# Cross-attention and a ternary feed-forward layer: weights in head-group blocks on one queue, and where two transposes are done

**Profiler page.** The page is one execution under the profiler, slowest core; times in us unless marked ns, Lnnn a source line. Parts: engine busy times, 40 slices in busy tenths (PEclk is TensorE's granted clock), DMA queues, the critical chain, the costliest instruction groups (busy, mean ns, idle before and its releaser), DMA issues.

```text
span 791.2 us, 12993 instructions
## 1 busy us (share of the span) xinstructions
PE 750.9 (95%) x4130; PEld 394.8 (50%) x4130; DVE 576.6 (73%) x1226; ACT 493.2 (62%) x675; POOL 200.7 (25%) x319
## 2 busy tenths in 40 slices
PE   3699989999999999999998889999999999999996
PEld 2566546556565655656552334444444444444442
DVE  5479868888888888887866656667667666666672
ACT  2388536666666666656564576666666666766763
POOL 5434535454544545432314200000000000000000
PEclk9799999999999999999999989999999999999999
DMA  9677224353544445345368144454444444544543
GB/s 322 231 248 290 103 68 136 123 156 131 160 124 149 140 133 166 108 133 206 122 213 286 52 115 116 111 121 111 107 109 107 116 119 119 119 114 111 114 103 83
DMA packets 115958, 112.68 MB, mean 142 GB/s; under 512 B 73039, under 2 KB 82255, under 8 KB 115911
## 3 DMA queue, kind: packets, MB, share of 16 engines
q1 hardware_dynamic: 114144, 108.98, 46.6%
q10 hardware_dynamic: 1767, 3.10, 1.1%
HBM read 68.00 MB, written 27.28 MB: 120 GB/s over the span
## 4 chain that ended last, share of the span: by engine, by line
PE 88%; DVE 5%; DMA 2%; ACT 2%; POOL 1%; issue 1%; SPq 0%; ACTq 0%
PE bank L792 14%; PE bank L778 13%; PE bank L780 13%; PE bank L702 12%; PE bank L630 11%; PE bank L617 4%; PE bank L644 4%; PE bank L620 4%; PE bank L676 3%; PE bank L683 3%; DVE part L1087 3%; PE bank L610 2%; DMA x_in<-in_x 2%; PE bank L665 2%; PE bank L648 1%
## 5 line engine op out<-in xcount | busy, mean ns | idle before, releaser
L778 PE MATMUL bank<-w_tern,xq_b 128*128 128x512 bf16 x512 | 196.1, 383 | 0.0
L780 PE MATMUL bank<-w_tern,xq_b 128*128 128x512 bf16 x512 | 195.9, 383 | 0.0
L1225 DVE TENSOR_TENSOR hid<-bank,gate 128x512 f32<-128x512 f32 x128 | 88.1, 688 | 103.4 <-ACT gate L966 103.4
L966 ACT ACTIVATE gate<-bank,s_gu 128x512 f32<-128x512 f32 x128 | 86.8, 678 | 99.7 <-PE bank L780 99.6
L792 PE MATMUL bank<-w_tern,hid_t 128*128 128x512 bf16 x512 | 131.9, 383 | 4.4 <-DMA hid_t<-hid_q 4.4
L702 PE MATMUL bank<-wo_sb,att_t 128*128 128x512 f32 x256 | 120.9, 603 | 1.1 <-DVE att_t L1121 1.1
L879 ACT ACTIVATE probs<-bank 128x512 f32<-128x512 f32 x128 | 66.1, 603 | 83.6 <-PE bank L665 83.6
L1228 DVE TENSOR_REDUCE hmax<-hid 128x1 f32<-128x512 f32 x128 | 87.8, 686 | 4.4
L1087 DVE TRANSPOSE_TENSOR_REDUCE part<-bank 128x16 f32<-128x512 f32 x128 | 80.3, 684 | 8.0 <-PE bank L648 8.0
L792 PEld LDWEIGHTS bank<-w_tern,hid_t 128*128 128x128 bf16 x512 | 50.5, 99 | 66.5 <-DMA hid_t<-hid_q 4.9
L584 POOL TENSOR_TENSOR s_gu<-x_b,w_mean 128x2 f32<-128x2 f32 x32 | 6.2, 195 | 305.1 <-DMA x_b<-x_d 305.1
(11 more groups left out here) (103 smaller groups left out, 1105.3 us busy)
## 6 DMA issues: line engine op xcount, KB each, us to landing
w_abs<-in_w_all SPq DMA_DIRECT2D x24, 512.0 KB, 4.7
w_raw<-in_w_all SPq DMA_DIRECT2D x24, 512.0 KB, 5.0
x_d<-x SPq DMA_DIRECT2D x32, 256.5 KB, 2.8
x_b<-x_d SPq DMA_DIRECT2D x32, 256.5 KB, 2.9
x_in<-in_x SPq DMA_DIRECT2D x32, 256.0 KB, 3.4
x_res<-in_x SPq DMA_DIRECT2D x32, 256.0 KB, 3.4
out_y<-y_out SPq DMA_DIRECT2D x32, 256.0 KB, 2.0
w_d<-w_t SPq DMA_DIRECT2D x24, 256.0 KB, 5.2
```

Source lines behind the costliest of these rows:

```text
L778: nc.tensor.matmul(gates[:], xq_b[:, four, c, :], w_tern[:, unit_place(u), c, :], start=(c == 0), stop=(c == KC - 1))
L780: mm_ = nc.tensor.matmul(ups[:], xq_b[:, four, c, :], w_tern[:, unit_place(FU + u), c, :], start=(c == 0), stop=(c == KC - 1))
L966: nc.scalar.activation(gate[:, u % 2, :], (where or GB[u % 2])[:], ACT.Silu, scale=s_gu[:, four, 0:1])\
L1225: nc.vector.tensor_tensor(hid[:, two, cols], (where or UB[u % 2])[:], gate[:, u % 2, :], ALU.mult)\
```

**Starting point.**

| | before |
|---|---|
| median of 3 runs | 794.01 us |
| profiled execution, its time / span | 793.23 / 791.2 us |
| PE busy | 750.9 us (95%) |
| DVE busy | 576.6 us (73%) |
| ACT busy | 493.2 us (62%) |
| POOL busy | 200.7 us (25%) |
| chain that ended last | PE 88%, DVE 5%, DMA 2%, ACT 2%, POOL 1%, issue 1% |

**Task.**

```python
# x (8, 512, 512), ctx (8, 120, 512), 16 heads of 32, INNER = 2048; float32
x = x + xattn(layernorm(x), ctx, ctx, mask, Wq, bq, Wk, bk, Wv, bv, Wo, bo)
x = x + ffn(layernorm(x), w_gate, w_up, w_down)
# xattn: softmax(q k^T / sqrt(32), masked) v, then @ Wo + bo
def bitlinear(x, w):          # activations to 8 bit per row, weights to -1, 0, 1 by their mean
    sx = 127.0 / clip(max(abs(x), axis=-1), 1e-5);  sw = 1.0 / clip(mean(abs(w)), 1e-5)
    return (clip(round(x * sx), -128, 127) / sx) @ (clip(round(w * sw), -1, 1) / sw).T
def ffn(x, w_gate, w_up, w_down):
    return bitlinear(silu(bitlinear(x, w_gate)) * bitlinear(x, w_up), w_down)
```

**Patch.**

- wq, wk and wv are laid out on the host by head group (KC blocks of 128 x 128 contiguous per partition) and loaded as four blocks each, all on SP's queue in order of use: x, then the first group's blocks, then the rest. bo and wo are loaded in slot 2. The first q projection is issued before the first k and v projections, and its three passes wait separately.
- near, low_half, is_low and sign are computed by DVE from the identity rather than by POOL.
- xq: ACT rounds z and casts it to xq row-major; PE's turn of it is gone, and the load of xq in the feed-forward stage is a transposing DMA. xq of a tile is stored one slot earlier.
- Last hidden tile: gate and up of tile 31 are issued ahead of down of tile 29; the rounded hidden tile is turned by PE into two PSUM banks and copied to hid_t by ACT and DVE, where it was cast and turned by DMA.

```diff
-        wq_hi = sb("wq_hi", [P, KC, D], F32R)
+        wq_hi = sb("wq_hi", [P, G, KC, P], F32R)      # likewise wq_lo, wk_sb, wv_sb
...
 # SP
             def load_tile(t, four):
-                sp.dma_start(xq_b[:, four], xq_d[t.value].rearrange("p (c n) -> p c n", c=KC))\
+                sp.dma_start_transpose(xq_b[:, four], xq_d[t.value])\
                     .then_inc(xq_b_in[four], 16)
...
+            def load_wq(m):
+                sp.dma_start(wq_sb[:, m, :], wq[m].rearrange("p c n -> p (c n)")).then_inc(wq_in[m], 16)
...
             for n in range(4):
                 load_x(n)
+            load_wq(0)
             load_ctx(0)
-            sp.dma_start(wk_sb[:], wk.rearrange("(c p) n -> p c n", p=P)).then_inc(wk_in, 16)
+            load_wk(0)
+            load_wv(0)
+            sp.dma_start(bv_sb[0:SK, :], bv.unsqueeze(0).broadcast_to([SK, D])).then_inc(bv_in, 16)
+            load_wk(1)
+            load_wv(1)
+            load_wq(1)
+            sp.dma_start(neg_in[:].rearrange("p b n -> p (b n)"), mask_row.broadcast_to([P, B * SK])).then_inc(mask_in, 16)
             load_x(4)
             load_x(5)
-            sp.dma_start(wo_sb[:], wo.rearrange("(c p) n -> p c n", p=P)).then_inc(wo_in, 16)
+            load_wq(2)
+            load_wk(2)
+            load_wv(2)
             load_x(6)
             load_ctx(1)
+            load_x(7)
+            load_wq(3)
+            load_wk(3)
+            load_wv(3)
             for n in range(4):
                 load_abs(n)
-            load_x(7)
             def slot(s):
...
+                if s == 2:
+                    sp.dma_start(bo_sb[:], bo.unsqueeze(0).broadcast_to([P, D])).then_inc(bo_in, 16)
+                    sp.dma_start(wo_sb[:], wo.rearrange("(c p) n -> p c n", p=P)).then_inc(wo_in, 16)
...
             def step(t):
-                for half in range(2):
-                    turn_hid(t, half, t.c % 4, t.c % 2)
+                if t.a or t.c < NS - 1:
+                    for half in range(2):
+                        turn_hid(t, half, t.c % 4, t.c % 2)
...
 # PE
-            def turn_xq(t, where=DEN):
-                pe.wait_ge(zr_out, t + 1)
-                halves = z[:, t % 4, :].bitcast(F16)
-                for c in range(KC):
-                    mm_ = nc.tensor.transpose(where[:, c * 64:(c + 1) * 64].bitcast(F16),
-                                              halves[:, 2 * c * P:2 * (c + 1) * P:2], ident16[:])
-                mm_.then_inc(xq_turned, 1)
...
             for n in range(4):
                 turn_x(n, SC[n])
-            pe.wait_ge(wk_in, 16)
-            pe.wait_ge(wv_in, 16)
+            project_q(0, DEN)
             project_kv(0, OX)
+            project_kv(1, PV)
             turn_x(4, PJ)
-            project_kv(1, PV)
-            pe.wait_ge(wq_hi_out, 1)
-            pe.wait_ge(wq_lo_out, 1)
-            project_q(0, DEN)
...
-                if s >= 7:
-                    pe.wait_ge(den_step, (s - 1) * 3 + 1)
-                    turn_xq(s - 7)
...
+            def turn_last(half, where):
+                pe.wait_ge(last_rounded[half], 1)
+                halves = hid[:, (NS - 1) % 2, :].bitcast(F16)
+                for c in range(8):
+                    col = (half * 8 + c) * P
+                    mm_ = nc.tensor.transpose(where[:, c * 64:(c + 1) * 64].bitcast(F16),
+                                              halves[:, 2 * col:2 * (col + P):2], ident16[:])
+                mm_.then_inc(last_turned, 1)
...
+                if peeled == NS - 2:
+                    for u in range(FU):
+                        gate_up(t + 1, u, nxt)
                 for u in range(FU):
-                    if peeled != NS - 1:
+                    if peeled is None or peeled < NS - 2:
                         gate_up(t + 1, u, nxt)
+                    if peeled == NS - 1 and u == 2:
+                        turn_last(0, PJ)
+                        turn_last(1, OX)
                     if peeled != 0:
                         down(t - 1, u, (t.c + 3) % 4, (t.c + 1) % 2)
-                    elif u != 2:
-                        pe.wait_ge(xq_out, 28 + (u + 1) // 2)
-                        turn_xq(28 + (u + 1) // 2)
...
 # ACT
-            def turned_xq(t, where=DEN):
-                act.wait_ge(xq_turned, t + 1)
+            def cast_xq(t):
+                act.wait_ge(zr_out, t + 1)
                 if t >= 2:
                     act.wait_ge(xq_stored[t % 2], (t // 2) * 16)
-                nc.scalar.activation(xq[:, t % 2, :], where[:, 0:256].bitcast(F16), ACT.Identity,
-                                     bias=consts[:, 1:2]).then_inc(xq_out, 1)
+                nc.scalar.activation(xq[:, t % 2, :], z[:, t % 4, :], ACT.Identity, bias=consts[:, 2:3]).then_inc(xq_out, 1)
...
-            nc.scalar.dma_start(wq_sb, wq.rearrange("(c p) n -> p c n", p=P)).then_inc(wq_in, 16)
...
-            act.wait_ge(wq_in, 16)
-            nc.scalar.activation(wq_hi[:], wq_sb, ACT.Identity, scale=DH ** -0.5).then_inc(wq_hi_out, 1)
-            for n in range(4):
+            turned_x(0, SC[0])
+            high_wq(0)
+            for n in range(1, 4):
                 turned_x(n, SC[n])
+            high_wq(1)
...
                 if s >= 6:
                     rounded(s - 6)
-                if s >= 7:
-                    turned_xq(s - 7)
                 if s + 2 < NS:
                     projected_k(s + 2, OX if s >= 5 else PJ)
+                if s >= 6:
+                    cast_xq(s - 6)
```

More of the change, by code:

```diff
@@ L148, in build @@
         region_w = cursor[0]
-        wq_hi = sb("wq_hi", [P, KC, D], F32R)
-        wq_lo = sb("wq_lo", [P, KC, D], F32R)
-        wk_sb = sb("wk_sb", [P, KC, D])
-        wv_sb = sb("wv_sb", [P, KC, D])
+        wq_hi = sb("wq_hi", [P, G, KC, P], F32R)
+        wq_lo = sb("wq_lo", [P, G, KC, P], F32R)
+        wk_sb = sb("wk_sb", [P, G, KC, P])
+        wv_sb = sb("wv_sb", [P, G, KC, P])
         xn_hi = [sb("xn_hi0", [P, KC, S], F32R)]
@@ L254, in sem @@
             return stack.enter_context(nc.semaphore(name))
-        mask_in, bias_in, bvo_in = sem("mask_in"), sem("bias_in"), sem("bvo_in")
-        wq_in, wk_in, wv_in, wo_in = sem("wq_in"), sem("wk_in"), sem("wv_in"), sem("wo_in")
+        mask_in, bias_in, bv_in, bo_in = sem("mask_in"), sem("bias_in"), sem("bv_in"), sem("bo_in")
+        wo_in = sem("wo_in")
+        wq_in = [sem(f"wq_in{m}") for m in range(G)]
+        wk_in = [sem(f"wk_in{m}") for m in range(G)]
+        wv_in = [sem(f"wv_in{m}") for m in range(G)]
         x_loaded = [sem(f"x_loaded{k}") for k in range(4)]
@@ L274, in build @@
         scores, max_turned, max_taken = sem("scores"), sem("max_turned"), sem("max_taken")
-        pv_done, o_proj, xq_turned, w_sum = sem("pv_done"), sem("o_proj"), sem("xq_turned"), sem("w_sum")
+        pv_done, o_proj, w_sum = sem("pv_done"), sem("o_proj"), sem("w_sum")
         gu_done, y_done = sem("gu_done"), sem("y_done")
@@ L288, in build @@
             sem("den_step"), sem("att_out"), sem("x1_out"), sem("ln2_step"), sem("z_step"))
-        setup_dve, pick_out, w_step = sem("setup_dve"), sem("pick_out"), sem("w_step")
+        setup_dve, pick_out, mask_out, w_step = sem("setup_dve"), sem("pick_out"), sem("mask_out"), sem("w_step")
+        last_turned = sem("last_turned")
+        last_rounded = [sem(f"last_rounded{half}") for half in range(2)]
+        last_evac = [sem(f"last_evac{half}") for half in range(2)]
         hid_out, hid_max, h_step, y_out_s = sem("hid_out"), sem("hid_max"), sem("h_step"), sem("y_out_s")
@@ L294, in build @@
             sem("spread_out"), sem("res_out"), sem("rstd2_step"), sem("s_gu_out"))
-        IDENT_DONE, POOL_SETUP = 10, 31
+        IDENT_DONE, POOL_SETUP = 10, 16
         block = stack.enter_context(nc.Block())
@@ L362, in store_y, with load_wk, load_wv @@
                 sp.dma_start(out_tiles[t.value], y_out[:, two, :]).then_inc(y_stored[two], 16)
+            def load_wq(m):
+                sp.dma_start(wq_sb[:, m, :], wq[m].rearrange("p c n -> p (c n)")).then_inc(wq_in[m], 16)
+            def load_wk(m):
+                sp.dma_start(wk_sb[:, m], wk[m]).then_inc(wk_in[m], 16)
+            def load_wv(m):
+                sp.dma_start(wv_sb[:, m], wv[m]).then_inc(wv_in[m], 16)
             for n in range(4):
                 load_x(n)
+            load_wq(0)
             load_ctx(0)
-            sp.dma_start(wk_sb[:], wk.rearrange("(c p) n -> p c n", p=P)).then_inc(wk_in, 16)
+            load_wk(0)
[5 more added lines that the diff above has]
+            sp.dma_start(neg_in[:].rearrange("p b n -> p (b n)"), mask_row.broadcast_to([P, B * SK])).then_inc(mask_in, 16)
             load_x(4)
             load_x(5)
-            sp.dma_start(wo_sb[:], wo.rearrange("(c p) n -> p c n", p=P)).then_inc(wo_in, 16)
+            load_wq(2)
+            load_wk(2)
+            load_wv(2)
             load_x(6)
             load_ctx(1)
+            load_x(7)
+            load_wq(3)
+            load_wk(3)
+            load_wv(3)
```

(172 more changed lines are left out.)

13 lines of the change are left out of this document (1 added, 12 removed).

**After the run.** Faster: a run takes 2.4% less time than it did.

The changed kernel takes 774.92 us (median of 4 runs, 772.96 to 776.55) against 794.17 us, now the median of 4 runs of the kernel before: ratio 0.9757, 95% interval 0.9732 to 0.9781, or 19.25 us less. In a second, later session it took 774.08 us against 793.81 us (ratio 0.9752, 0.9728 to 0.9776), where one execution of the kernel before, at 2769.3 us, is left out as slow. The executions of the changed kernel differ by 3.6 us in the first session, those of the kernel before by 1.2 us. The profiled execution took 776.55 us, its span is 774.7 us.

A forecast was written before the change was run, and what follows sets the result against it. In steady state only TensorE was taken to set the pace; elsewhere the gain is its idle time. Start, slots, transition and tail sum: 794.0 - 13 - 6 - 6 - 4.5 = 764.5 us, range 756 to 777.

The forecast's parts named there:

- Start: Before the first head scores: loading x first brings them from 32.38 to near 18.5 us; 13 us saved and kept.
- Slots: Attention slots: turning xq on TensorE costs 0.24 us a slot in 25 slots; dropping it saves 6.0 us.
- Passage between the stages: From attention to feed-forward: TensorE idles 8.05 us, mostly waiting for xq, and seven turns cost 1.7; 6 us saved.
- End: Last hidden tile: TensorE's turns replace the 4.38 us wait for the transposing DMA and speed the last matmuls; 4.5 us saved.
- The way to slower: Feed-forward loop: xq's turning load delays the hidden tiles' turns, 1.3 us in each of 32 tiles, ending at 806 us; unlikely.

**Why the direction was right and the size 10 us short.**

The kernel became faster by 19.25 us (2.4%), where 29.5 us (764.5) were forecast. Three parts of the change made it so, read from the traces of the two kernels (the changed one as run again in a second session, 774.08 us). The new start gave 7.6 us: the first scores come at 21.46 instead of 32.38 us, and 3.3 are given back in slot 0, the stretch from these scores to the next ones. The turn of xq taken off TensorE gave 6.9 us in the attention slots (12.27 instead of 12.56 us in each of 24 slots). The last tile turned by TensorE gave 4.05 us. With 0.5 us in the passage between the stages (from the scores of the last slot to the first silu of feed-forward tile 3) this makes 19.1; slots 1 to 6 give 0.5 back, and the two spans differ by 18.6. With one part at a time put back, the kernel took 781.6 us (start), 781.0 us (turn of xq) and 776.9 us (end), against 774.1 to 774.9 us with all three.

Two steps of the forecast failed, by about as much each: that the earlier start is kept (5.4 us too much), and that the idle time of the passage goes with the turns (5.5 us too much). The other two terms were off by less than 1 us.

- **Start: 13 us forecast, "kept by the later slots"; 7.6 came.** Right was that x waited behind the weights. The first scores were forecast at 18.5 us, which is 13.9 us earlier, though the sum took 13; they came at 21.2 to 21.7, because the first q projection took 5.18 to 5.41 us for 12 matmuls, where 2.75 us is usual later. And the gain was not kept: slot 0 grew from 9.08 to 12.40 us. Before the change POOL had normalised row tile 5 at 25.71 us, 7.8 us ahead of its turn by TensorE. Now it is done at 24.30 us, 1.4 us earlier only, while the scores begin 10.9 us earlier: TensorE waits 1.77 us for it, and runs slowly for a stretch of the slot. With POOL's step cut to 64 columns slot 0 took 9.74 us and the kernel 2.7 us less. On the Trainium skill's page "Trainium Kernel Development and Optimization", section Key Constraints, DMAs of the SP and ACT queues run on the same 16 engines and interleave; the trace agrees (373 GB/s from 10 to 20 us with two queues, 380 with one), so the order of the loads, not their rate, is what changed.
- **Slots: 6.0 forecast, 6.9 came.** The forecast counted 0.24 us between two starts for the four small matmuls of a turn. In a stage where TensorE is busy for 60.00 of 60 us they cost 0.29 us a slot: the k projection behind them took 1.10 us and takes 1.04 now.
- **Passage between the stages: 6 forecast, 0.5 came.** The forecast read the idle 8.05 us of TensorE, "mostly waiting for xq around the last turns", as time that goes with the turns. With the turns put back alone the passage took 63.52 us, without them 63.10, and 65.04 in another execution. The wait for xq was only the one in sight: beside it runs a chain on ACT and DVE (the first silu, the first gate product, then the division of the last attention output), which ends 18.2 us after the scores of the last slot with the turns and 18.4 us without; and some 20 us later ACT is busy for 7.9 of 8 us either way. So TensorE waits for DVE's results instead: 9.3 us in all, where 5.4 us of waits on xq are gone. One of these waits, 2.93 us for the last attention output, was followed by a granted clock of 0.50, and the 16 matmuls behind it took 8.75 and 10.05 us, 1.7 to 3.0 more than the 7.03 they take with no idle time ahead of them; with the turns no wait at this place was longer than 1.1 us and the clock stayed at 1.00. Exchanging two steps of the chain on DVE shortened the passage by 4.5 us and the kernel to 768.1 us. Whether this exchange would give as much with the turns still on TensorE was not run.
- **End: 4.5 forecast, 4.05 came.** The wait of 4.38 us and the slow last products (5.31 us for 16) went, for 1.07 us of turns and 0.9 us in which TensorE waits at gate and up of the last tile.
- **The way to slower** (the turning load of xq delays the turns of the hidden tiles) did not show: from the first silu of feed-forward tile 3 to that of tile 31 every trace takes 290.08 us, with the plain load of xq and with the turning one, though this lands in 2.7 us where the plain one took 2.2.

The range, 756 to 777 us, held the time because it left room for such losses, not because the sum was right: 774.92 us is 2 us from its upper end, and one more miss of this size would have left it. That the time fell inside is in part luck.

**What to carry to other kernels.**

An idle engine's wait is worth what remains when it is taken away: before counting it as gain, follow the other engines through the same stretch and look for the chain that would end next. In a stage in which one engine is busy without a gap, work taken off it is gained in full, as the 0.29 us a slot were here. A start that comes earlier meets the next producer earlier too; the gain is read at the slot after the first, not at the first.

**What the runs showed of the hardware that was not expected.**

- Short idle times of TensorE were followed by stretches at half clock, and which ones varied. After 1.77 us of idle in slot 0 the granted clock was 0.60 from 24.45 to 28.40 us in one trace; in another the clock was 1.00 after that wait and 0.56 from 30.10 to 33.50 us, after the next wait of 2.02 us. After the 2.93 us in the passage it was 0.50 from 417 to 420 us, and 16 matmuls took 8.75 us in one execution and 10.05 in another, against 7.03 where no idle time came first. After the 2.6 us wait of slot 7 the slot took 17.0 to 17.3 us in six of eight traces (granted 0.90) and 15.3 in the other two (1.00).
- The first q projection of the new start ran at 0.43 us a matmul (5.18 us for 12), the pace of the lower level (1.2 GHz) for 512 columns, while the row of that stretch gives a granted clock of 1.00; later ones take 0.23. The Trainium skill's page "TensorE: Matmul & The Clock Gate", Part 1, says that the array is throttled by default and released by activity, with 426.7 ns from start to start of 512 columns while cold. The pace in the trace agrees; the granted clock beside it does not, and no run here says why.
- A DMA that turns 128 KB from HBM beside two that turn the hidden tile cost the loop nothing: 290.08 us for 28 tiles with it and without, while the mean busy share of the DMA engines rose from 0.47 to 0.49 from 500 to 750 us.
